# Attention over 2304 tokens: value products in blocks of three key tiles, and a third of the probability tiles summed by adding DMA transfers

**Profiler page.** The page is one execution under the profiler, slowest core; times in us unless marked ns, Lnnn a source line. Parts: engine busy times, 40 slices in busy tenths (PEclk is TensorE's granted clock), DMA queues, the critical chain, the costliest instruction groups (busy, mean ns, idle before and its releaser), DMA issues.

```text
span 1901.9 us, 29352 instructions; the slowest of 8 cores (1875.3 to 1901.9 us)
## 1 busy us (share of the span) xinstructions
PE 1804.7 (95%) x10734; PEld 1249.3 (66%) x10734; DVE 1428.7 (75%) x1720; ACT 723.3 (38%) x1400; POOL 228.0 (12%) x383
## 2 busy tenths in 40 slices
PE   4899999899999999999999999999999999999987
PEld 3788888899855565656555565556565564556657
DVE  6744455398779898999888998999799996666534
ACT  1433331000044444444444444444444445555331
POOL 0000000000001112121211222121211112110000
PEclk9888899999999999999999999999999999999989
DMA  6356777636356637353545446353735336532103
GB/s 191 100 176 188 214 199 209 180 86 151 88 116 136 142 97 175 73 128 97 135 115 123 109 95 160 85 128 88 159 105 115 95 97 161 127 87 61 41 19 115
DMA packets 193781, 236.24 MB, mean 124 GB/s; under 512 B 28935, under 2 KB 180127, under 8 KB 193339
## 3 DMA queue, kind: packets, MB, share of 16 engines
q1 hardware_dynamic: 159921, 187.77, 39.3%
q0 software_dynamic: 15104, 34.48, 7.4%
q10 hardware_dynamic: 18615, 12.12, 2.4%
HBM read 166.00 MB, written 68.27 MB: 123 GB/s over the span
## 4 chain that ended last, share of the span: by engine, by line
PE 62%; DMA 8%; SPq 1%; DVE 1%; issue 1%; ACT 1%; ACTq 0%; DVEq 0%
PE attend_sum L1545 21%; PE attend_s L1576 12%; PE attend_guest L1466 11%; PE attend_s L1577 11%; DMA attend_q_block_last<-row_logits_scratch 4%; DMA space<-row_logits_scratch 3%; PE attend_guest L1500 2%; PE attend_guest L1482 1%; SPq L405 1%; PE mix_ps L1952 1%; PE mix_ps L1982 1%; PE mix_ps L1996 1%; PE mix_ps L2038 1%; PE mix_ps L1983 0%; PE mix_ps L2012 0%
## 5 line engine op out<-in xcount | busy, mean ns | idle before, releaser
L1658 ACT ACTIVATE attend_prob<-attend_s 128x480 f32<-128x480 f32 (+1 forms) x1080 | 540.8, 553 | 635.8 <-PE attend_s L1577 629.5
L1700 DVE TENSOR_REDUCE attend_part_max<-attend_guest 128x1 f32<-128x768 f32 x540 | 508.0, 951 | 108.9 <-PE attend_guest L1466 107.7
L1732 DVE TENSOR_TENSOR attend_prob_sum<-attend_prob_sum,attend_prob 128x960 f32<-128x960 f32 (+1 forms) x480 | 540.9, 1127 | 32.6 <-ACT attend_prob L1658 29.5
L1545 PE MATMUL attend_sum<-attend_prob,space 128*64 128x480 f32 (+1 forms) x2160 | 478.8, 565 | 0.0
L1576 PE MATMUL attend_s<-space 128*128 128x480 f32 (+1 forms) x1080 | 417.9, 387 | 35.3 <-DMA attend_q_block_last<-row_logits_scratch 18.0
L1577 PE MATMUL attend_s<-space 113*128 113x480 f32 x864 | 331.1, 383 | 0.0
L1466 PEld LDWEIGHTS attend_guest<-ka,qa 128*128 128x128 f32 x1080 | 183.4, 189 | 176.5 <-issue 102.9
L1466 PE MATMUL attend_guest<-ka,qa 128*128 128x384 f32 x1080 | 298.0, 363 | 0.3 <-DVE attend_part_max L1700 0.2
L1545 PEld LDWEIGHTS attend_sum<-attend_prob,space 128*64 128x64 f32 x2160 | 134.2, 137 | 220.1 <-issue 137.1
L1576 PEld LDWEIGHTS attend_s<-space 128*128 128x128 f32 x1080 | 205.6, 190 | 106.6 <-issue 38.6
L766 PE MATMUL prepare_product<-space,prepare_w_split 128*128 128x480 f32 (+1 forms) x1008 | 242.5, 401 | 8.2 <-DVE space L971 4.2
(11 more groups left out here) (150 smaller groups left out, 1236.2 us busy)
## 6 DMA issues: line engine op xcount, KB each, us to landing
space<-k_split_scratch SPq DMA_DIRECT2D x108, 192.0 KB, 4.3
space<-row_logits_scratch SPq DMA_DIRECT2D x600, 30.0 KB
space<-q_split_scratch SPq DMA_DIRECT2D x48, 360.0 KB
q_split_scratch<-prepare_qk_split SPq DMA_DIRECT2D x24, 480.0 KB, 3.8
k_split_scratch<-prepare_qk_split SPq DMA_DIRECT2D x48, 240.0 KB, 3.9
space<-q_split_scratch SPq DMA_DIRECT2D x48, 240.0 KB
row_logits_scratch<-prepare_row_split SPq DMA_DIRECT2D x72, 144.0 KB, 3.0
column_logits_scratch<-prepare_column_split SPq DMA_DIRECT2D x36, 288.0 KB, 5.0
```

Source lines behind the costliest of these rows:

```text
L1545: mm = nc.tensor.matmul(psO[s * D:(s + 1) * D, 0:QN[c]], v[:, v_tile(t), s * D:(s + 1) * D], prob[:, (n * SLOTS + m) % NPB, s, 0:QN[c]], s ...
L1658: nc.scalar.activation(prob[:, (n * SLOTS + m) % NPB, s, 0:QN[c]], psS[(2 * m + s) % NSB][:, 0:QN[c]], ACT.Exp).then_inc(exped, 1)
L1700: nc.vector.tensor_reduce(part_max[:, half, t, j:j + 1], psG[g][:, :, 0:HN], mybir.AxisListType.XY, ALU.max).then_inc(guest_read, 1)
L1732: nc.vector.tensor_tensor(sums, sums, prob[:, buf, :, 0:QN[c]], ALU.add).then_inc(added, 1)
```

**Old kernel.**

| what | value |
|---|---|
| time, median of 3 runs | 1889.74 us (1882.86 to 1904.21) |
| the profiled execution: own time, span of its slowest core | 1904.0 us, 1901.9 us |
| spans of the eight cores | 1875.3 to 1901.9 us |
| TensorE busy | 1804.7 us (95%) |
| VectorE busy | 1428.7 us (75%) |
| ScalarE busy | 723.3 us (38%) |
| GpSimd busy | 228.0 us (12%) |
| DMA | 236.24 MB, mean 124 GB/s |
| chain of waits | TensorE 62%, DMA 8% of the span |

**Task.**

```python
qkv = (x.reshape(B, S, dim) @ qkv_w + qkv_b).reshape(B, S, 3, nh, hd)
...
attn = jnp.einsum('bqc,bkc->bqk', q * scale, k)
...
attn = (attn.reshape(B * nh, h, w, h, w) + rel_h[:, :, :, :, None] + rel_w[:, :, :, None, :]).reshape(B * nh, S, S)
attn = jax.nn.softmax(attn, axis=-1)
out = (attn @ v).reshape(B, nh, h, w, hd)
...
x = x + _L0_conv_ref(_gn(x), ...)
x = x + _L1_conv_ref(_gn(x), ...)
```

**Change tried.** In pairs 0 to 4 the value products of three slots are issued together instead of two. There are eight probability buffers instead of four. VectorE takes a slot's maxima first and adds the probabilities of a block of three slots behind them. The tiles 1, 4, 7, 10, 13 and 16 of a chunk are not added by VectorE: GpSimd issues a DMA transfer for each, the first a copy into a second sum, the others transfers that add to it, each behind the one before. VectorE adds that second sum to its own at the chunk's end. The steps that use the sums move one slot later. In the last pair the blocks of two, four buffers and VectorE's additions of all tiles stay.

```diff
...
 SLOTS = QC * KT
-NPB = 4
+NPB, NPB_LAST = 8, 4
 NSB = 3
-WB = 2
+WB, WB_LAST = 3, 2
+MOVED = (1, 4, 7, 10, 13, 16)
+SUM_AT, SUM_AT_LAST = 3, 2
+def weigh_block(n):
+    return WB if n < LAST else WB_LAST
+def prob_buffer(slot):
+    return slot % (NPB if slot < LAST * SLOTS else NPB_LAST)
+def slot_before(slot):
+    return next((x for x in range(slot - 1, -1, -1) if prob_buffer(x) == prob_buffer(slot)), None)
+def moved_tiles(n):
+    return MOVED if n < LAST else ()
+def own_tiles(n):
+    return [t for t in range(KT) if t not in moved_tiles(n)]
+OWN_SUMS = [len(own_tiles(n)) - 1 + (n < LAST) for n in range(NP)]
+def own_sums(chunk):
+    n = chunk // QC
+    return sum(OWN_SUMS[:n]) * QC + chunk % QC * OWN_SUMS[n] if n < NP else sum(OWN_SUMS) * QC
+def own_sums_with(n, m):
+    return own_sums(n * QC + m // KT) + max(own_tiles(n).index(m % KT), 1)
+def moves(chunk):
+    return min(chunk, LAST * QC) * len(MOVED) * 16
+def moves_with(n, m):
+    return moves(n * QC + m // KT) + (MOVED.index(m % KT) + 1) * 16
 UNITS = 2 * KT * KG
...
         for c in range(QC):
             chunk = n * QC + c - 1
             if chunk >= 0:
-                slots[n][c * KT + 2][1].append(("sum", chunk // QC, chunk % QC))
+                slots[n][c * KT + (SUM_AT if chunk < LAST * QC else SUM_AT_LAST)][1].append(("sum", chunk // QC, chunk % QC))
     for tile, m in TILE_SLOT.items():
         slots[LAST][m][1].append(("tile", LAST, tile))
         slots[LAST][m + 2][1].append(("rows", LAST, tile))
...
 FIRST_QUERIES, FIRST_KEYS = (1, 4), [(0, 3), (6, 7), (9, 10)]
-SUM_SLOTS = [(4, 6, 10, 12, 14)] * LAST + [(3, 3, 3, 3, 3)]
+SUM_SLOTS = [(5, 7, 11, 13, 15)] * LAST + [(4, 4, 4, 4, 4)]
 READ = {g: sum(kind in ("unit", "turn") for kind, _, _ in ORDER[:i + 1]) for i, g in enumerate(ORDER)}
...
 LATE_SLOT = 4
-INVERT_SLOT = [9] * LAST + [7]
+INVERT_SLOT = [10] * LAST + [8]
 SUM_MOVES = 6
...
         ident = shared.ident
         load_q, load_rows, load_max, load_kv = shared.load_q, shared.load_rows, shared.load_max, shared.load_kv
         pe_ones = sb("ones", [P, D])
-        prob = sb("prob", [P, NPB, 2, QMAX])
+        prob = sb("prob", [P, NPB_LAST, 2, QMAX])
         acc = sb("prob_sum", [P, 2, 2, QMAX])
         o = sb("o", [P, 2, QMAX])
         inverse = sb("inverse", [P, QMAX])
...
         with ExitStack() as early:
             sb = tensor_in(early, "right")
             sb("max_pass", [P, 2 * HALF + 2 * S], F32R)
+            more_prob = sb("prob_more", [P, NPB - NPB_LAST, 2, QMAX])
+            move_acc = sb("prob_sum_moved", [P, 2, QMAX])
         qa, ka = shared.qa, shared.ka0
         x1 = tensor_in(keep, "right")("x1", [TT, NTT, CO])
         sb = tensor_in(ctx, "right")
...
         normalised = sem("normalised")
         weighed = sem("weighed")
         added = sem("added")
+        moved = sem("moved")
         unit_done = sem("unit_done")
         summed = sem("summed")
...
         f_view = rowsD.rearrange("b (t h) r k c -> (b t) (h r k) c", h=TR)
         a_view = aD[0:LAST].rearrange("o p q -> p o q")
+        def probabilities(slot):
+            buf = prob_buffer(slot)
+            return prob[:, buf] if buf < NPB_LAST else more_prob[:, buf - NPB_LAST]
         def tile_bank(tile):
             if tile not in END_TILES:
...
                             pool.wait_ge(guest_read, READ["turn", n + 1, half])
                             store_max(pool, n + 1, half)
+                def move(n, m):
+                    c, t = m // KT, m % KT
+                    sums, p = move_acc[:, :, 0:QN[c]], probabilities(n * SLOTS + m)[:, :, 0:QN[c]]
+                    pool.wait_ge(exped, n * (2 * SLOTS) + 2 * m + 2)
+                    if t == MOVED[0]:
+                        pool.wait_ge(added, own_sums(n * QC + c))
+                        pool.dma_start(sums, p).then_inc(moved, 16)
+                    else:
+                        pool.wait_ge(moved, moves_with(n, m) - 16)
+                        pool.dma_start(sums, p, accum_op=ALU.add).then_inc(moved, 16)
                 for n in range(NP):
                     for m in range(SLOTS):
                         c, t = m // KT, m % KT
...
                             pool.wait_ge(scores, n * (2 * SLOTS) + 2 * m)
                             load_for_units(n, m)
                             load_paced(n, m)
+                            if (m - 1) % KT in MOVED:
+                                move(n, m - 1)
                         if chunk < 0:
                             continue
                         at = SUM_SLOTS[n]
...
                     if n == 0 and c == 0:
                         pe.wait_ge(ones_set, 1)
-                    pe.wait_ge(added, n * SLOTS + (c + 1) * KT)
+                    pe.wait_ge(added, own_sums(n * QC + c + 1))
                     for s in range(2):
                         mm = nc.tensor.matmul(psG[g][s * D:(s + 1) * D, 0, 0:QN[c]], pe_ones[:],
                                               acc[:, (n * QC + c) % 2, s, 0:QN[c]], start=True, stop=True)
...
                         pe.wait_ge(o_copied, n * QC + c)
                     for s in range(2):
                         mm = nc.tensor.matmul(psO[s * D:(s + 1) * D, 0:QN[c]], v[:, v_tile(t), s * D:(s + 1) * D],
-                                              prob[:, (n * SLOTS + m) % NPB, s, 0:QN[c]], start=t == 0, stop=t == KT - 1)
+                                              probabilities(slot)[:, s, 0:QN[c]], start=t == 0, stop=t == KT - 1)
                     mm.then_inc(weighed, 1)
                 def pair(n):
...
                         for g in after:
                             guest(g)
-                        slot = n * SLOTS + m
-                        if slot and slot % WB == 0:
-                            for due in range(slot - WB, slot):
-                                weigh(due)
+                        if m and m % weigh_block(n) == 0:
+                            for due in range(m - weigh_block(n), m):
+                                weigh(n * SLOTS + due)
+                        elif n and m == 0:
+                            for due in range(SLOTS - weigh_block(n - 1), SLOTS):
+                                weigh((n - 1) * SLOTS + due)
                 pe.wait_ge(shared.hot_set, 2)
                 for n in range(NP):
                     pair(n)
-                for due in range(NP * SLOTS - WB, NP * SLOTS):
+                for due in range(NP * SLOTS - weigh_block(LAST), NP * SLOTS):
                     weigh(due)
                 guest(END[0])
...
             @block.scalar
             def _(act):
+                def wait_for_buffer(slot):
+                    if slot is None:
+                        return
+                    n, m = slot // SLOTS, slot % SLOTS
+                    act.wait_ge(weighed, slot + 1)
+                    if m % KT in moved_tiles(n):
+                        act.wait_ge(moved, moves_with(n, m))
+                    else:
+                        act.wait_ge(added, own_sums_with(n, m))
                 def copy_out(chunk):
                     n, c = chunk // QC, chunk % QC
...
                             act.wait_ge(scores, n * (2 * SLOTS) + 2 * m + s + 1)
                             if s == 0:
-                                act.wait_ge(weighed, max(n * SLOTS + m - NPB + 1, 0))
-                                act.wait_ge(added, max(n * SLOTS + m - NPB + 1, 0))
-                            nc.scalar.activation(prob[:, (n * SLOTS + m) % NPB, s, 0:QN[c]], psS[(2 * m + s) % NSB][:, 0:QN[c]],
+                                wait_for_buffer(slot_before(n * SLOTS + m))
+                            nc.scalar.activation(probabilities(n * SLOTS + m)[:, s, 0:QN[c]], psS[(2 * m + s) % NSB][:, 0:QN[c]],
                                                  ACT.Exp).then_inc(exped, 1)
                         if n == LAST and t + KG < KT:
                             for part in range(2):
                                 load_rows(act, n, c, t // KG + 1, t % KG, part, rows_loaded[t % KG])
                         if t == 0 and n * QC + c:
                             copy_out(n * QC + c - 1)
-                        if t == 2 and 0 < n * QC + c <= LAST * QC:
+                        if t == SUM_AT and 0 < n * QC + c <= LAST * QC:
                             copy_sum(n * QC + c - 1)
                         if n < LAST:
                             continue
...
                 def add(n, m):
                     c, t = m // KT, m % KT
-                    chunk, buf = n * QC + c, (n * SLOTS + m) % NPB
-                    if t == 0:
+                    chunk, own = n * QC + c, own_tiles(n)
+                    if t not in own or t == own[0]:
                         return
-                    sums = acc[:, chunk % 2, :, 0:QN[c]]
+                    sums, p = acc[:, chunk % 2, :, 0:QN[c]], probabilities(n * SLOTS + m)[:, :, 0:QN[c]]
                     dve.wait_ge(exped, n * (2 * SLOTS) + 2 * m + 2)
```

(24 more changed lines are left out.)

**Estimate beforehand.** TensorE was taken to set the pace, busy 194.5 of 200 us. Sum: 1889.7 - 15 (block borders) - 5 (maxima ahead of sums) + 12 (waits at chunk ends) = about 1882 us, range 1857 to 1935.

**Effect.** Run time went up by 10.3%.

| | before | after |
|---|---|---|
| time, median | 1896.97 us (1882.86 to 2040.57, 4 runs) | 2085.76 us (2074.43 to 2141.66, 4 runs) |
| profiled execution: own time, slowest core | 1904.0 us, 1901.9 us | 2074.43 us, 2071.8 us |
| spans of the eight cores | 1875.3 to 1901.9 us | 2035.3 to 2071.8 us |
| TensorE busy | 1804.7 us (95%) | 1833.7 us (89%) |
| VectorE busy | 1428.7 us (75%) | 1324.5 us (64%) |

The change makes the kernel 10.3% slower: ratio 1.103, 95% interval 1.096 to 1.110. The ratios leave out runs in which one die ran at a lower clock; the medians and ranges of the table include them.

The account below looks back on a forecast made before the run.

Parts of the forecast that it names:

- the price of the transfers: 150 transfers of 491 KB on half-busy DMA engines: 2.1 to 4.2 us of all sixteen each, share to 0.8 or beyond.
- the row loads would come later: Row loads that TensorE already waits for by up to 2.3 us come later; no size of its own in the sum.
- 0.5 us a chunk for the last transfer: At each chunk's end VectorE waits in order for the last transfer; charged 0.5 us per chunk, 12 us.
- 3.8 us to landing: Plain transfers of this size land in 3.8 us, adding ones later; the chunk's last is issued some 5 us before VectorE's wait.
- The saved block borders: TensorE, pairs 0 to 4: blocks fall from 225 to 150, about 0.2 us of borders each, 15 us off the path.
- the block itself has no slack: TensorE's value matmuls come every 0.22 us, eight in 1.76 us, so only the block's borders can gain.
- the 5 us put on maxima ahead of sums: VectorE's maxima ahead of the sums hand PSUM back sooner, sums run partly under 2.6 us of value products: 5 us gained.
- VectorE's relief: VectorE, at 88%, adds 12 times instead of 17 in each of 25 chunks: 141 us less, mostly off the path.
- The way to the other side: Adding reads both operands at full cost, DMA engines saturate, five pairs stretch 4%, about 1935 us; slower by over 1%: 0.35.
- The forecast of buffers coming back late: In the slow case with saturated DMA engines, every buffer comes back late; part of the 4% stretch to about 1935 us.

**Why the prediction missed.**

The kernel became 10.3% slower, 2086 us, where 1882 us and a range up to 1935 us were predicted. The main cause is the bytes of the 150 transfers on DMA engines that were already half busy. With the adding transfers cut to a fifteenth of their bytes, and everything else in place, the time was 1946.8 us: 139 of about 190 us gone. With plain copies of all the bytes in place of the additions it was 2030.9 us, still 7% over before.

**The step that failed is the price of the transfers.** The prediction knew their load: engines busy for 0.8 of the time, or beyond, where 0.74 was measured in a kernel that had grown slower, and 2.1 to 4.2 us of all engines for each, where it was 2.5 us by an estimate. It also said that the row loads would come later. But its sum has no term for that: it holds only 0.5 us a chunk for the last transfer, 12 us in all. With the transfers the kernel took 2086 us, without them 1922 us, so they cost about 164 us. The runs show three costs.

- Row loads come late. TensorE stood 28 us for them before and 64 us after. When VectorE's wait for the last transfer and its addition at the chunk's end were left out, that rose to 106 us, the DMA share to 0.81, and the kernel still took 2038 us, 8% over before. The loads that TensorE needs three slots later share the engines with 480 KB transfers. The Trainium skill ("DMA: Bandwidth & Descriptors", section "Issuing engines are not separate DMA queues") says that transfers from different issuing engines run on the same 16 DMA engines and interleave; the trace agrees, with these 28, 64 and 106 us.
- The wait at the chunk's end. The prediction reasoned from 3.8 us to landing, a row of plain stores at another time, and an issue some 5 us ahead. The transfers landed in 5.6 us, and each waits for the one before it, which put off the issue of the last in the chunk looked at. VectorE stood 4.0 us a chunk, 99 us in all, and TensorE stood 91 us for maxima. Taking away this wait and the addition behind it bought 47 us (ratio 1.080 instead of 1.103); taking away the last transfer of each chunk, which ends the wait and a sixth of the traffic, gave 1999 us (1.060).
- The clock. After a stand of 5.6 us the granted clock was at its lower level, 1.2 GHz, for some microseconds, with score matmuls 0.39 us apart instead of 0.22. From 700 to 1500 us it averaged 0.94 instead of 1.00, and busy time per matmul rose by 4%, about 27 us of 800, or some 40 us over the five pairs by an estimate. It follows from the stands, and no run parts it from them. The Trainium skill ("TensorE: Matmul & The Clock Gate", section "Part 1: The HAM clock gate (the "warmup" mystery)") tells of a gate that throttles by default and is released by activity; these rows agree, with 0.51 granted around the end of the stand and 1.00 again once TensorE had worked on. No term of the sum held this.

**Adding at DMA costs more than copying, but that was the smaller part.** Copies of the same bytes took 1.85 us of the sixteen engines instead of 2.5, and the kernel 2031 us: a third of the loss back.

**The saved block borders were real, larger than forecast, and did not pay.** The prediction took 75 borders of 0.2 us off TensorE's path, 15 us. The borders do keep their size (0.32 us ahead of a block and 0.46 us for the guest pair behind it), so that many fewer are paid. But with blocks of three and no transfers the kernel took 1922 us with VectorE's sums bunched, and 1920 us with VectorE's order as before: 1.9% and 1.4% slower, not 1% faster.

Two readings failed here. The first is that the block itself has no slack, from eight value matmuls in 1.76 us. Twelve take 2.57 us, so the four more cost 0.20 us each and not 0.22: some 0.15 us of a block is paid once, whatever its length. With it, a block fewer saves about 0.35 us, and the 75 about 26 us, by an estimate. The second is that the block was looked at on TensorE alone. No guest (a score product of the next pair, whose maximum VectorE takes) comes during 2.5 us of value products. With its order as before, VectorE, busy for 86 to 88% of the stage, stood 2.15 us there and was behind when the guests came again; TensorE then waited some 25 us for maxima that it had waited 0.2 us for. More lies in gaps too short to show as idle. Counted from start to start of the matmuls, the run without transfers and with bunched sums gained 20 us around the value products of the five pairs, and lost 37 us ahead of guests and 14 us elsewhere. The 14 us are not explained. The eight buffers and the later steps with the sums were in both runs, and were not tested alone. This also judges the 5 us put on maxima ahead of sums: with the maxima first the kernel was no faster (1922 against 1920 us).

**VectorE's relief was off the path, as predicted,** and bought nothing that shows: its busy time fell by 104 us, where 141 were forecast, while the kernel lost 190.

**The way to the other side** that the prediction named, DMA engines filled up and buffers late, had the right resource. The forecast of buffers coming back late did not come true: ScalarE waited for one twice on the profiled core, 15 us in all. The row loads and the chunk's last addition did the damage. The 1935 us named for this case was 150 us short, and still 100 us short of the kernel without the wait at the chunk's end.

Put on one after the other, the blocks cost about 1.9%, the transfers with nobody waiting for them at the chunk's end another 6.1 points, and that wait with its addition the last 2.3. In another order the shares would differ: a wait that is taken away makes room for the others.

**What to carry to other kernels.**

Work taken from an engine that is busy for 88% of the time is worth only what that engine is waited for, here 0.2 us, while the resource that it moves to pays for it. Before moving work to DMA, look for loads that the critical engine already waits for, as extra traffic can multiply those waits, here from 28 to 64 us at a mean share of only 0.74. Do not let an engine that frees buffers wait in order for a fresh transfer: give the transfer more work to land behind. And a longer block on one engine is a longer silence for its neighbour, which a neighbour near 90% with two buffers between did not bridge here.

**What the runs showed of the hardware.**

- The 150 transfers between SBUF buffers, about 472 KB each and 125 of them adding, took 2.5 us of the sixteen engines on average, plain copies 1.85 us (estimates from the queue's share). The issue of an adding one kept GpSimd busy for 0.92 us, that of a copy for 0.57 us.
- Adding transfers of 64 columns instead of 960 still landed after a median of 4.5 us, against 5.7 us, with the engines 0.60 busy: a fifteenth of the bytes took a fifth off the time to landing.
- Two sums of VectorE into the same tile in a row start 1.25 us apart; in turn, a maximum starts 1.07 us after a sum and a sum 0.87 us after a maximum.
- A block of eight value matmuls between guests takes 1.76 us and one of twelve 2.57 us, in nearly all blocks with 480 columns: 0.20 us a matmul, and some 0.15 us once.
